# A macaron layer on eight cores: the weight quantiser's first pass over a strip is woven into the second pass over the strip before it

## The chip, the cores and the metric

The kernel runs on all 8 cores of one Trainium2 chip, one batch row on each core. The metric is the device time in microseconds (us) of the slowest core. A core has a matrix engine (PE), a vector engine (DVE), a scalar engine (ACT), GpSimd (POOL) and a sync engine (SP), each with an instruction stream of its own; the streams meet only at semaphores. Here SP, ACT and POOL also issue the transfers between the chip's memory (HBM) and the on-chip buffers.

## The reference: what is computed

A layer of three parts over x of 2048 x 2048 on each core: half a feed-forward block, an attention over the embedding axis, and half a feed-forward block again, each behind a layer norm. What matters here is how the feed-forward weights are prepared; both blocks share them:

```python
def ternary_quant(w_fp32, g=64):
    w = w_fp32.astype(jnp.bfloat16)
    w_g = w.reshape(-1, g)                       # groups of 64 along the input axis
    scale = jnp.clip(jnp.mean(jnp.abs(w_g), axis=-1, keepdims=True), 1e-08, None)
    q = jnp.clip(jnp.round(w_g / scale), -1, 1)
    w_hat = (q * scale).reshape(w.shape)
    return w + jax.lax.stop_gradient(w_hat - w)

gu = einsum('bsd,hd->bsh', x, ternary_quant(w_gate_up))   # w_gate_up: 16384 x 2048
h  = silu(gate) * up;  hn = rms_norm(h)
y  = einsum('bsh,dh->bsd', hn, ternary_quant(w_proj))     # w_proj: 2048 x 8192
x = x + 0.5 * ffn(layernorm(x)); x = x + attn(layernorm(x)); x = x + 0.5 * ffn(layernorm(x))
```

## The kernel before

Everything is written out by a small planner (`Prog`). `p.op` and `p.dma` append an instruction to the stream of one engine, with waits worked out from named buffers (`r=` what it reads, `w=` what it writes). An engine's stream is exactly the order in which these calls stand in the Python program. A transfer is issued from the stream named in `p.dma`: "po" is POOL, "sp" is SP. All transfers of the quantiser loop are issued from POOL. `p.barrier()` makes every engine wait for all the others.

The program loads x, casts the attention weights with transfers, runs the quantiser (lines 233 to 341), a barrier, and then the first feed-forward block, attention, and the second feed-forward block.

The quantiser handles 24 jobs in turn (`jobs`, line 250): 16 strips of w_gate_up ("gu") and 8 of w_proj ("wp"). A job is 16 tiles of 128 x 1024, `ec` = 0 to 15. Each job has two passes.

- **First pass** (lines 252 to 273), per tile: POOL issues the load of the tile with a cast from f32 to bf16 into one of 20 buffers `q_wt` (line 261); ACT takes the absolute value into one of two `q_aw` (line 262); two matmuls on PE add the group sums of the tile into PSUM banks P0 and P1, one for each half of the columns (line 267).
- **Between the passes** (line 275): two DVE instructions turn P0 and P1 into the scales `q_sbf`. All 16 tiles must have been added by then.
- **Second pass** (lines 280 to 341), per tile: two matmuls spread the scales over 128 partitions (banks P2 to P5, lines 286 and 295), two ACT copies bring them into one of four `q_Ssb` (lines 290 and 299), six DVE instructions compare the tile with plus and minus the threshold, subtract, and multiply with the scale (lines 304 to 327: two into `q_T`, three into `q_m`, and the last one, the product at line 325, into one of three `q_wh`), and POOL issues the store of `q_wh` to `s_wgu` or `s_wp` (lines 328 to 341).

So POOL's stream reads: 16 loads of job s, 16 stores of job s, 16 loads of job s+1, and so on. ACT's stream reads: 16 absolute values, 32 copies, 16 absolute values. The trace shows every transfer under line 127, the body of `p.dma`, and tells them apart by the tiles.

Of the kernel before, what the change touches and what calls it, by code (L numbers as in the profile page):

```python
# [10 lines left out]
AF = mybir.ActivationFunctionType  # L11
# [18 lines left out]
MS = {"sp": "msp", "pe": "mpe", "act": "mact", "dve": "mdve", "po": "mpo"}  # L30
# [125 lines left out]
def build(phases=None):  # L156
# [6 lines left out]
    p = Prog()  # L163
# [7 lines left out]
    wguT = nc.dram_tensor("wguT", [D, 2 * H], F32, kind="ExternalInput").ap()  # L171
    wpT = nc.dram_tensor("wpT", [H, D], F32, kind="ExternalInput").ap()
# [31 lines left out]
    P = [ps(f"P{i}", [128, 512], F32) for i in range(8)]  # L204
# [28 lines left out]
    if want_ffn and not SUB["noquant"]:  # L233
        with ExitStack() as qx:
            qsb = lambda nm, sh, dt: qx.enter_context(nc.sbuf_tensor(nm, sh, dt))
            ind16 = qsb("ind16s", [128, 512], BF16)
            sel16 = qsb("sel16s", [32, 2048], BF16)
            wt = [qsb(f"q_wt{i}", [128, 1024], BF16) for i in range(20)]
            aw = [qsb(f"q_aw{i}", [128, 1024], BF16) for i in range(2)]
            s_bf = qsb("q_sbf", [32, 1024], BF16)  # L240
            S_sb = [qsb(f"q_Ssb{i}", [128, 1024], BF16) for i in range(4)]
            m1 = [qsb(f"q_m1{i}", [128, 1024], BF16) for i in range(2)]
            m2 = [qsb(f"q_m2{i}", [128, 1024], BF16) for i in range(2)]
            Tp = [qsb(f"q_T{i}", [128, 1024], BF16) for i in range(2)]
            wh = [qsb(f"q_wh{i}", [128, 1024], BF16) for i in range(3)]

            p.dma("sp", ind16[:, :], ind16_d, w=("ind16",))
            p.dma("sp", sel16[:, :], sel16_d, w=("sel16",))

            jobs = [("gu", st) for st in range(16)] + [("wp", st) for st in range(8)]  # L250
            for sti, (kind, st) in enumerate(jobs):
                for ec in range(16):
                    wi = (sti * 16 + ec) % 20
                    wslot = f"q_wt{wi}"
                    if kind == "gu":
                        src = wguT[ec * 128:(ec + 1) * 128, st * 1024:(st + 1) * 1024]
                    else:
                        hg, dgq = st // 2, st % 2
                        hq = hg * 16 + ec
                        src = wpT[hq * 128:(hq + 1) * 128, dgq * 1024:(dgq + 1) * 1024]  # L260
                    p.dma("po", wt[wi][:, :], src, w=(wslot,))
                    p.op("act", lambda e, ec=ec, wi=wi:
                         e.activation(out=aw[ec % 2][:, :], in_=wt[wi][:, :],  # L263
                                      func=AF.Abs),
                         r=(wslot,), w=(f"q_aw{ec % 2}",))
                    for nn in range(2):
                        p.op("pe", lambda e, ec=ec, nn=nn:
                             e.matmul(P[nn][0:32, :], ind16[:, ec * 32:(ec + 1) * 32],  # L268
                                      aw[ec % 2][:, nn * 512:(nn + 1) * 512],
                                      start=(ec == 0), stop=(ec == 15)),  # L270
                             r=(f"q_aw{ec % 2}", "ind16"),
                             w=((f"P{nn}",) if ec in (0, 15) else ()),
                             inc=(MS["pe"] if nn == 1 else None))
                for nn in range(2):
                    p.op("dve", lambda e, nn=nn:
                         e.tensor_scalar(out=s_bf[:, nn * 512:(nn + 1) * 512],
                                         in0=P[nn][0:32, :], scalar1=1.0 / 64,
                                         scalar2=1e-8, op0=ALU.mult, op1=ALU.max),
                         r=(f"P{nn}",), w=("q_sbf",))
                for ec in range(16):  # L280
                    wi = (sti * 16 + ec) % 20
                    wslot = f"q_wt{wi}"
                    sslot, mslot, nslot, whs = (f"q_Ssb{ec % 4}", f"q_m1{ec % 2}",
                                                f"q_m2{ec % 2}", f"q_wh{ec % 3}")
                    p.op("pe", lambda e, ec=ec:
                         e.matmul(P[2 + ec % 2][:, :],  # L286
                                  sel16[:, ec * 128:(ec + 1) * 128],
                                  s_bf[:, 0:512], start=True, stop=True),
                         r=("q_sbf", "sel16"), w=(f"P{2 + ec % 2}",))
                    p.op("act", lambda e, ec=ec:  # L290
                         e.activation(out=S_sb[ec % 4][:, 0:512],  # L291
                                      in_=P[2 + ec % 2][:, :], func=AF.Copy),
                         r=(f"P{2 + ec % 2}",), w=(sslot,))
                    p.op("pe", lambda e, ec=ec:
                         e.matmul(P[4 + ec % 2][:, :],
                                  sel16[:, ec * 128:(ec + 1) * 128],
                                  s_bf[:, 512:1024], start=True, stop=True),
                         r=("q_sbf", "sel16"), w=(f"P{4 + ec % 2}",))
                    p.op("act", lambda e, ec=ec:
                         e.activation(out=S_sb[ec % 4][:, 512:1024],  # L300
                                      in_=P[4 + ec % 2][:, :], func=AF.Copy),
                         r=(f"P{4 + ec % 2}",), w=(sslot,))
                    tslot = f"q_T{ec % 2}"
                    p.op("dve", lambda e, ec=ec:
                         e.tensor_scalar(out=Tp[ec % 2][:, :], in0=S_sb[ec % 4][:, :],  # L305
                                         scalar1=THRC, scalar2=None, op0=ALU.mult),
                         r=(sslot,), w=(tslot,))
                    p.op("dve", lambda e, ec=ec, wi=wi:
                         e.tensor_tensor(out=m1[ec % 2][:, :], in0=Tp[ec % 2][:, :],  # L309
                                         in1=wt[wi][:, :], op=ALU.is_lt),  # L310
                         r=(tslot, wslot), w=(mslot,))
                    p.op("dve", lambda e, ec=ec:
                         e.tensor_scalar(out=Tp[ec % 2][:, :], in0=S_sb[ec % 4][:, :],  # L313
                                         scalar1=-THRC, scalar2=None, op0=ALU.mult),
                         r=(sslot,), w=(tslot,))
                    p.op("dve", lambda e, ec=ec, wi=wi:
                         e.tensor_tensor(out=m2[ec % 2][:, :], in0=Tp[ec % 2][:, :],  # L317
                                         in1=wt[wi][:, :], op=ALU.is_gt),
                         r=(tslot, wslot), w=(nslot,))
                    p.op("dve", lambda e, ec=ec:  # L320
                         e.tensor_tensor(out=m1[ec % 2][:, :], in0=m1[ec % 2][:, :],  # L321
                                         in1=m2[ec % 2][:, :], op=ALU.subtract),
                         r=(nslot,), w=(mslot,))
                    p.op("dve", lambda e, ec=ec:
                         e.tensor_tensor(out=wh[ec % 3][:, :], in0=m1[ec % 2][:, :],  # L325
                                         in1=S_sb[ec % 4][:, :], op=ALU.mult),
                         r=(mslot, sslot), w=(whs,))
                    if kind == "gu":
                        j0 = st * 8
                        dst = s_wgu[j0 * 128:(j0 + 8) * 128,  # L330
                                    ec * 128:(ec + 1) * 128].rearrange(
                                        "(j pp) c -> pp j c", pp=128)
                        srcap = wh[ec % 3][:, :].rearrange("pp (j c) -> pp j c", j=8)
                        p.dma("po", dst, srcap, r=(whs,), w=("s_wgu",),
                              sem="d_" + whs)
                    else:
                        hg, dgq = st // 2, st % 2
                        hq = hg * 16 + ec
                        row0 = (dgq * 64 + hq) * 128
                        p.dma("po", s_wp[row0:row0 + 128, :], wh[ec % 3][:, :],  # L340
                              r=(whs,), w=("s_wp",), sem="d_" + whs)
        p.barrier()
# [559 lines left out]
```

How the kernel before makes its waits and increments, by code:

```python
        def run(eng):  # L846
            for fn, waits, inc, n in p.streams[name]:
                for s, v in waits:
                    eng.wait_ge(sems[s], v)
                inst = fn(eng)
                if inc is not None:
                    inst.then_inc(sems[inc], n)
```

## Time and profile before

| what | value |
|---|---|
| time, median of 2 runs | 11763.86 us (11584.92 to 11942.81) |
| the profiled execution's own time | 10997.8 us |
| its span, slowest core (core 6) | 10995.2 us |
| spans of the eight cores | 10881.0 to 10995.2 us |
| DVE busy over the span | 2355.2 us (21%) |
| PE busy over the span | 8062.3 us (73%) |
| POOL busy over the span | 852.0 us (8%) |

The profiled execution is 766 us shorter than the median of the two runs shown; the rows of the trace are those of the profiled one. A busy share is an average over the stages: the quantiser, which stands in the first quarter of the span, has other limits than the matrix products behind it. A row of the timeline gives the start, the duration, the engine, the line, the operation, and, in square brackets, how long the engine had been idle and what ended that idle time.

### The profile page before, as it was taken

How to read it: one execution, taken by the hardware profiler on the slowest of the kernel's cores; microseconds unless marked ns; L12 is line 12 of the kernel's file. 1: busy time of each engine (PE TensorE's matmuls, PEld its weight loads, DVE VectorE, ACT ScalarE, POOL GpSimd, SP SyncE). 2: the span in 40 equal slices, each digit the busy share in tenths (PEclk: the TensorE clock that was granted, in tenths of full speed). 3: DMA queues.
4: the chain of work that ended last, by engine and by line, in shares of the span. 5: the costliest groups of instructions: out<-in, count | busy, mean ns of one | idle time of the engine just before them, and what ended most of it. 6: DMA issues, size and time to landing. Idle time of an engine off the chain costs nothing.

```text
span 10995.2 us, 105176 instructions; the slowest of 8 cores (10881.0 to 10995.2 us)
## 1 busy us (share of the span) xinstructions
PE 8062.3 (73%) x33472; PEld 3254.7 (30%) x33472; DVE 2355.2 (21%) x3705; ACT 1893.2 (17%) x2667; POOL 852.0 (8%) x1334
## 2 busy tenths in 40 slices
PE   0223333333499999899997779769789998899997
PEld 0000000000134434344443233334334443344443
DVE  0256556555400010200100110001220001200100
ACT  0233333333311100011102111220211100011100
POOL 0222222111000000000000111110000000000000
PEclk9755555555688999899999889889999999899998
DMA  9743443333122246322275222556322246322267
GB/s 144 90 84 77 85 87 76 86 87 88 39 75 84 91 139 202 112 91 92 92 206 152 69 81 94 183 172 176 115 74 92 92 137 194 124 92 92 85 200 223
DMA packets 811393, 1257.23 MB, mean 114 GB/s; under 512 B 302160, under 2 KB 482640, under 8 KB 806256
## 3 DMA queue, kind: packets, MB, share of 16 engines
q1 hardware_dynamic: 457296, 747.05, 22.2%
q0 software_dynamic: 187680, 352.41, 14.7%
q10 hardware_dynamic: 165888, 151.07, 4.3%
q8 instruction: 290, 4.75, 0.2%
q14 instruction: 239, 1.96, 0.1%
HBM read 1166.34 MB, written 251.66 MB: 129 GB/s over the span
## 4 chain that ended last, share of the span: by engine, by line
PE 59%; DVE 16%; DMA 10%; issue 10%; ACT 3%; POOL 1%; DVEq 1%; ACTq 0%; POOLq 0%; SPq 0%
PE P L478 17%; PE P L497 16%; PE P L575 15%; PE P L632 4%; DMA q_wt<-wguT 3%; DVE q_m L309 2%; DVE q_m L317 2%; DVE q_m L321 2%; PE P L813 2%; DVE q_T L313 2%; DVE q_T L305 2%; PE P L792 1%; DMA s_v<-a_vst 1%; DMA Wu_f<-s_h 1%; PE P L713 1%
## 5 line engine op out<-in xcount | busy, mean ns | idle before, releaser
L478 PE MATMUL P<-xn_f,Wg_f 128*128 128x512 bf16 x8192 | 1883.6, 388 | 133.0 <-DVE xn_f L428 133.0
L575 PE MATMUL P<-Wu_f,Wg_f 128*128 128x512 bf16 x8192 | 1822.8, 384 | 146.3 <-DMA Wu_f<-s_h 85.6
L497 PE MATMUL P<-xn_f,Wu_f 128*128 128x512 bf16 x8192 | 1851.8, 385 | 0.0
L268 PE MATMUL P<-q_aw,ind16s 128*32 128x512 bf16 x768 | 374.4, 590 | 1269.4 <-ACT q_aw L263 1268.6
L575 PEld LDWEIGHTS P<-Wu_f,Wg_f 128*128 128x128 bf16 x8192 | 806.1, 99 | 1168.7 <-issue 240.3
L478 PEld LDWEIGHTS P<-xn_f,Wg_f 128*128 128x128 bf16 x8192 | 792.1, 99 | 1214.7 <-issue 415.2
L497 PEld LDWEIGHTS P<-xn_f,Wu_f 128*128 128x128 bf16 x8192 | 811.4, 99 | 998.4 <-issue 137.3
L508 DVE TENSOR_TENSOR hst_f<-sgb_f,P 128x512 bf16<-128x512 bf16 x512 | 352.0, 687 | 3424.9 <-PE P L497 3399.0
L286 PE MATMUL P<-q_sbf,sel16s 32*128 32x512 bf16 x384 | 223.4, 582 | 699.7 <-ACT q_Ssb L291 657.9
L632 PE MATMUL P<-a_Wsl,a_xn 128*128 128x512 bf16 x2048 | 488.9, 400 | 130.9 <-DVE a_xn L428 66.1
L127 POOL DMA_DIRECT2D s_h<-hst_f x256 | 138.4, 541 | 5541.6 <-DVE hst_f L508 5465.7
L488 ACT ACTIVATE sgb_f<-P 128x512 bf16<-128x512 f32 x512 | 305.8, 597 | 1333.3 <-PE P L478 1333.2
L268 PEld LDWEIGHTS P<-q_aw,ind16s 128*32 128x32 bf16 x768 | 51.5, 101 | 1584.1 <-issue 1584.1
L263 ACT ACTIVATE q_aw<-q_wt 128x1024 bf16<-128x1024 bf16 x384 | 404.2, 1056 | 635.0 <-DMA q_wt<-wguT 395.5
L586 DVE TENSOR_TENSOR hst_f<-P,sgb_f 128x512 f32<-128x512 f32 x128 | 88.6, 692 | 1837.2 <-PE P L575 1825.2
L291 ACT ACTIVATE q_Ssb<-P 128x512 bf16<-128x512 f32 x384 | 228.9, 596 | 882.8 <-DVE q_wh L325 795.8
L632 PEld LDWEIGHTS P<-a_Wsl,a_xn 128*128 128x128 bf16 x2048 | 205.3, 101 | 416.7 <-issue 201.2
L127 POOL DMA_DIRECT2D s_wgu<-q_wh x256 | 228.5, 893 | 1285.3 <-DVE q_T L305 1190.6
L286 PEld LDWEIGHTS P<-q_sbf,sel16s 32*128 32x128 bf16 x384 | 39.0, 102 | 880.1 <-issue 879.7
L515 ACT ACTIVATE Msb_f<-hst_f 128x1024 bf16<-128x1024 bf16 x128 | 135.2, 1057 | 932.8 <-DVE hst_f L508 932.8
L515 ACT ACTIVATE h2b_f<-hst_f 128x1024 bf16<-128x1024 bf16 x128 | 135.2, 1057 | 930.8 <-DVE hst_f L508 930.8
L713 PE MATMUL P<-st_kb,st_qb 128*128 128x512 bf16 x1024 | 254.7, 405 | 51.8 <-ACT st_ats L755 27.4
(104 smaller groups left out, 4984.2 us busy)
## 6 DMA issues: line engine op xcount, KB each, us to landing
Wg_f<-s_wp SPq DMA_DIRECT2D x1024, 256.0 KB, 3.9
Wg_f<-s_wgu SPq DMA_DIRECT2D x256, 512.0 KB, 3.2
Wu_f<-s_wgu SPq DMA_DIRECT2D x256, 512.0 KB, 3.2
Wu_f<-s_h ACTq DMA_DIRECT2D x1024, 128.0 KB, 4.1
q_wt<-wguT POOLq DMA_DIRECT2D x256, 256.0 KB, 12.4
s_wgu<-q_wh POOLq DMA_DIRECT2D x256, 256.0 KB, 3.2
s_h<-hst_f POOLq DMA_DIRECT2D x256, 256.0 KB, 2.7
st_kb<-s_k SPq DMA_DIRECT2D x128, 512.0 KB, 5.1
```

Of the source, the lines that this page charges most:

```text
L127: return self.op(q, lambda e, a=dst, b=src: e.dma_start(out=a, in_=b), r=r, w=w, inc=self.dsem(sem), n=16)
L263: e.activation(out=aw[ec % 2][:, :], in_=wt[wi][:, :], func=AF.Abs),
L268: e.matmul(P[nn][0:32, :], ind16[:, ec * 32:(ec + 1) * 32], aw[ec % 2][:, nn * 512:(nn + 1) * 512], start=(ec == 0), stop=(ec == 15)),
L286: e.matmul(P[2 + ec % 2][:, :], sel16[:, ec * 128:(ec + 1) * 128], s_bf[:, 0:512], start=True, stop=True),
L478: e.matmul(pg[nn][:, :], Wg[j % 2][:, ec * 128:(ec + 1) * 128], xn[ec][:, nn * 512:(nn + 1) * 512], start=(ec == 0), stop=(ec == 15)),
L488: e.activation(out=sgb[:, nn * 512:(nn + 1) * 512], in_=pg[nn][:, :], func=getattr(AF, SUB["silu_fn"])),
L497: e.matmul(P[4 + nn][:, :], Wu[j % 2][:, ec * 128:(ec + 1) * 128], xn[ec][:, nn * 512:(nn + 1) * 512], start=(ec == 0), stop=(ec == 15)),
L508: e.tensor_tensor(out=hst[:, nn * 512:(nn + 1) * 512], in0=sgb[:, nn * 512:(nn + 1) * 512], in1=P[4 + nn][:, :], op=ALU.mult),
L515: e.activation(out=h2b[j % 2][:, :], in_=hst[:, :], func=AF.Square),
L575: e.matmul(P[d][:, :], Wp[j2 % 4][:, d * 128:(d + 1) * 128], hrd[j2 % 4], start=(j2 == 0), stop=(j2 == NJ - 1)),
L632: e.matmul(P[sl % 2][:, :], xn[ec][:, sl * 128:(sl + 1) * 128], Wsl[hh][:, (ec % 8) * 512: (ec % 8 + 1) * 512], start=(ec == 0), stop=(ec ...
L713: e.matmul(P[bank][:, :], qb[sc % 4][:, half * 128: half * 128 + 128], kb[sc % 4][:, fc * 512:(fc + 1) * 512], start=(sc == 0), stop=(sc = ...
```

## The change

The first pass becomes a helper `q_p1(sti, ec)`: the same load, absolute value and two matmuls for one tile of one job. The 16 tiles of job 0 are called ahead of the loop. In the loop the first pass no longer stands in front of the scales; instead the second pass of job `sti` calls the helper for tiles of job `sti + 1`: four of them (0 to 3) at the head of step `ec` = 0, one (`ec` + 3) at the head of each step `ec` = 1 to 12, none in steps 13 to 15, and none at all in the last job. The numbers of instructions, their shapes, the buffers and the banks are unchanged.

```diff
             jobs = [("gu", st) for st in range(16)] + [("wp", st) for st in range(8)]
+
+            def q_p1(sti, ec):
+                kind, st = jobs[sti]
+                wi = (sti * 16 + ec) % 20
+                wslot = f"q_wt{wi}"
...
+                p.dma("po", wt[wi][:, :], srcw, w=(wslot,))
+                p.op("act", lambda e, ec=ec, wi=wi:
+                     e.activation(out=aw[ec % 2][:, :], in_=wt[wi][:, :],
+                                  func=AF.Abs),
+                     r=(wslot,), w=(f"q_aw{ec % 2}",))
+                for nn in range(2):
+                    p.op("pe", lambda e, ec=ec, nn=nn:
+                         e.matmul(P[nn][0:32, :], ind16[:, ec * 32:(ec + 1) * 32],
+                                  aw[ec % 2][:, nn * 512:(nn + 1) * 512],
+                                  start=(ec == 0), stop=(ec == 15)),
...
+            for ec in range(16):
+                q_p1(0, ec)
             for sti, (kind, st) in enumerate(jobs):
-                for ec in range(16):
-                    wi = (sti * 16 + ec) % 20
-                    wslot = f"q_wt{wi}"
...
                 for ec in range(16):
+                    if sti + 1 < len(jobs):
+                        if ec == 0:
+                            for e2 in range(4):
+                                q_p1(sti + 1, e2)
+                        elif ec < 13:
+                            q_p1(sti + 1, ec + 3)
                     wi = (sti * 16 + ec) % 20
                     wslot = f"q_wt{wi}"
```

## Rows read from the trace of the kernel before

**Rows 1.** The page: its first line, and the shares by engine of part 4.
```profile
span 10995.2 us, 105176 instructions; the slowest of 8 cores (10881.0 to 10995.2 us)
...
PE 59%; DVE 16%; DMA 10%; issue 10%; ACT 3%; POOL 1%; DVEq 1%; ACTq 0%; POOLq 0%; SPq 0%
```

**Rows 2.** Table by stretch: from the first second pass to the last product, then the rest.
```profile
core 6: us, PE busy (x) PEld busy (x) DVE busy (x) ACT busy (x) POOL busy (x), PEclk, DMA share, GB/s
422.38:2821.72 2399.34, 776.57 (x1500) 125.42 (x1499) 1401.34 (x2350) 837.05 (x1134) 493.24 (x751) 0.51 0.39 83
2821.72:10995.20 8173.48, 7268.73 (x31936) 3126.57 (x31936) 952.10 (x1348) 1036.89 (x1514) 312.66 (x529) 0.93 0.39 123
```

**Rows 3.** Waits, 375 to 2835 us: waiter, whom for, us in total, times, longest.
```profile
POOL s_wgu L127 <- DVE q_T L305: 1190.6, 231, 47.9
DVE q_sbf L276 <- PE P L268: 1103.9, 24, 416.7
...
POOL s_wp L127 <- DVE q_T L305: 618.0, 117, 28.7
```

**Rows 4.** Timeline of one gu job's end and the next one's start, DVE.
```profile
1314.78 0.69 DVE L325 TENSOR_TENSOR q_wh<-q_m,q_Ssb 128x1024 bf16<-128x1024 bf16 x1 [0.17 <-DVE q_m L321]
1344.94 1.47 DVE L276 TENSOR_SCALAR q_sbf<-P 32x512 bf16<-32x512 f32 x2 [29.47 <-PE P L268]
1348.68 0.43 DVE L305 TENSOR_SCALAR q_T<-q_Ssb 128x1024 bf16<-128x1024 bf16 x1 [2.27 <-ACT q_Ssb L300]
```

**Rows 5.** Timeline of the same stretch: POOL, the first absolute value, its matmul pair.
```profile
1316.66 0.89 POOL L127 DMA_DIRECT2D s_wgu<-q_wh  x1 [3.87 <-issue]
1317.54 8.56 POOL L127 DMA_DIRECT2D q_wt<-wguT  x16
...
1323.38 1.06 ACT L263 ACTIVATE q_aw<-q_wt 128x1024 bf16<-128x1024 bf16 x1 [23.75 <-DMA q_wt<-wguT]
...
1324.58 1.01 PE L268 MATMUL P<-q_aw,ind16s 128*32 128x512 bf16 x2 [32.78 <-ACT q_aw L263]
1325.78 0.58 PE L268 MATMUL P<-q_aw,ind16s 128*32 128x512 bf16 x1 [0.19 <-ACT q_aw L263]
```

**Rows 6.** First load of a job alone, issue to landing: shortest and longest of 22.
```profile
DMA to landing us min/median/max: 4.7/4.7/4.7
...
DMA to landing us min/median/max: 6.5/6.5/6.5
```

**Rows 7.** Timeline, first step of a second pass: PE, DVE, then POOL.
```profile
1244.85 0.58 PE L286 MATMUL P<-q_sbf,sel16s 32*128 32x512 bf16 x1 [1.72 <-DVE q_sbf L276]
...
1246.98 0.43 DVE L305 TENSOR_SCALAR q_T<-q_Ssb 128x1024 bf16<-128x1024 bf16 x1 [2.27 <-ACT q_Ssb L300]
...
1250.57 0.69 DVE L325 TENSOR_TENSOR q_wh<-q_m,q_Ssb 128x1024 bf16<-128x1024 bf16 x1 [0.17 <-DVE q_m L321]
...
1251.89 0.91 POOL L127 DMA_DIRECT2D s_wgu<-q_wh  x1 [27.80 <-DVE q_T L305]
```

**Rows 8.** Timeline, two products in the midst of a second pass, DVE.
```profile
1267.67 0.69 DVE L325 TENSOR_TENSOR q_wh<-q_m,q_Ssb 128x1024 bf16<-128x1024 bf16 x1 [0.17 <-DVE q_m L321]
...
1271.86 0.69 DVE L325 TENSOR_TENSOR q_wh<-q_m,q_Ssb 128x1024 bf16<-128x1024 bf16 x1 [0.17 <-DVE q_m L321]
```

**Rows 9.** Timeline of one wp job's end and the next one's start: DVE, POOL, ACT.
```profile
2621.18 0.69 DVE L325 TENSOR_TENSOR q_wh<-q_m,q_Ssb 128x1024 bf16<-128x1024 bf16 x1 [0.17 <-DVE q_m L321]
...
2622.47 0.54 POOL L127 DMA_DIRECT2D s_wp<-q_wh  x1 [3.37 <-DVE q_wh L325]
...
2627.84 1.06 ACT L263 ACTIVATE q_aw<-q_wt 128x1024 bf16<-128x1024 bf16 x1 [21.36 <-DMA q_wt<-wpT]
```

**Rows 10.** DMA issues, 375 to 2835 us: count, KB each, median us to landing.
```profile
s_wgu<-q_wh POOLq DMA_DIRECT2D x256, 256.0 KB, 3.2
q_wt<-wguT POOLq DMA_DIRECT2D x249, 256.0 KB, 12.1
...
s_wp<-q_wh POOLq DMA_DIRECT2D x128, 256.0 KB, 2.3
```

More of the change, by code:

```diff
@@ L250, in build @@
             jobs = [("gu", st) for st in range(16)] + [("wp", st) for st in range(8)]
-            for sti, (kind, st) in enumerate(jobs):
-                for ec in range(16):
-                    wi = (sti * 16 + ec) % 20
-                    wslot = f"q_wt{wi}"
[L255 to L273, printed above, removed]
@@ new lines, in q_p1 @@
+            def q_p1(sti, ec):
+                kind, st = jobs[sti]
+                wi = (sti * 16 + ec) % 20
+                wslot = f"q_wt{wi}"
+                if kind == "gu":
+                    srcw = wguT[ec * 128:(ec + 1) * 128, st * 1024:(st + 1) * 1024]
+                else:
+                    hg, dgq = st // 2, st % 2
+                    hq = hg * 16 + ec
+                    srcw = wpT[hq * 128:(hq + 1) * 128, dgq * 1024:(dgq + 1) * 1024]
+                p.dma("po", wt[wi][:, :], srcw, w=(wslot,))
[8 more added lines that the diff above has]
+                                  start=(ec == 0), stop=(ec == 15)),
+                         r=(f"q_aw{ec % 2}", "ind16"),
+                         w=((f"P{nn}",) if ec in (0, 15) else ()),
+                         inc=(MS["pe"] if nn == 1 else None))
```

## The prediction

> **What bounds the kernel now.** I read the page first [rows 1]: PE carries 59% of the chain that ended last and DVE 16%. The table by stretch [rows 2] parts two stages: the 8173.48 us behind the quantiser, with PE busy for 7268.73 of them, which the change does not touch, and the quantiser's 2399.34 us, in which no engine is near full (DVE 1401.34, ACT 837.05). The waits of that stretch [rows 3] tell why: DVE waits 24 times, 1103.9 us in all, for the first pass's matmuls, and POOL waits for DVE again and again. One job's end and the next one's start show it [rows 4]: the last product starts at 1314.78, then DVE idles until 1344.94 and compares again at 1348.68. Within a second pass DVE is the bound: 4.19 us from product to product [rows 8].
>
> A job is thus 16 steps and one gap: from the last product's start to the first product's start of the next job it takes 1348.68 - 1314.78 = 33.90 us, and 1250.57 - 1246.98 = 3.59 us more from the first threshold to the first product [rows 4, 7], together 37.5.
>
> **What the change gains.** With the first pass done beforehand, the gap holds only the two scale instructions, the spreading matmul, the copies and the first four comparisons: 0.8 us to the end of the product and on, then 1348.68 - 1344.94 = 3.74, then 3.59 [rows 4, 7], 8.1 in all. If nothing else happened, 23 gaps would shrink by 29.4 us: a gain of 676 us. This is the most that can come of it.
>
> **What it costs: order.** No instruction is added, but each stream is in program order, and the new place of each helper call puts waits ahead of the work they were meant to run beside. Step `ec` now reads, on POOL: load (ec+3), store (ec); on ACT: absolute value (ec+3), copies (ec); on PE: first-pass pair (ec+3), spreading matmuls (ec). Follow step `ec`, 1 to 12:
>
> 1. POOL's load (ec+3) stands behind the store of step ec-1, and that store waits for DVE's product of ec-1. Its buffer, too, is the one that step ec-1 reads (16 tiles on, 3 ahead, 20 buffers), so even ahead of that store it would have to wait for that step's comparisons.
> 2. The absolute value waits for this load to land. Behind it in ACT's stream stand the copies of step ec; behind the pair in PE's stream stand the spreading matmuls of step ec.
> 3. DVE's step ec waits for those copies. Its product releases the store of ec, and with it the next load.
>
> So it is a ring: DVE, store, load, landing, absolute value, pair, spreading, copies, DVE, with one load in flight and nothing beside it. Every link has a row, since the old gap runs through the same links once a job:
>
> - Product start to the first absolute value: 1323.38 - 1314.78 = 8.6 us behind a gu store [rows 4, 5]; in it the store's issue is 0.89, the load starts at 1317.54 and lands some 5.8 later. The other 15 gaps behind a gu store run from 7.7 to 9.5. Behind a wp store the shortest is 2627.84 - 2621.18 = 6.7 [rows 9]; the longest of seven is 8.4, and I take 7.5. The landing itself was 4.7 to 6.5 for the 22 jobs' first loads [rows 6].
> - Absolute value to its pair: 1324.58 - 1323.38 = 1.20. Two matmuls take 1.01 where one takes 0.58 [rows 5], so they start 0.43 apart and the spreading matmul follows 0.85 after the first.
> - Spreading matmul to first threshold: 1246.98 - 1244.85 = 2.13. Threshold to product: 3.59 [rows 7].
>
> Sum: 8.6 + 1.20 + 0.85 + 2.13 + 3.59 = 16.4 us per step behind gu stores, 15.3 behind wp stores, in place of 4.19. The landing is what I know least, since a lone load is not in the trace: below it is bounded by the quickest store, 2.3, above by the median load of a burst, 12.1 [rows 10]. I take the first load of each job, which follows a store with DVE and ACT idle, as each load will now.
>
> The gap between jobs in the new order: the four loads of step 0 are issued behind the last store, so the chain is 8.6, three more absolute values at the burst's pace (1325.78 - 1324.58 = 1.2 each [rows 5]), and 7.77: 20.0 us (18.9 behind wp), and 8.1 ahead of the last job. The scales' two instructions lie beside the loads; without that cover they would cost 1.5 a job. Steps 13 to 15 have no helper call, and run at 4.19.
>
> **The sum**, from the first threshold at 422 to the last product at 2822 [rows 2]: 192 steps (16 jobs x 12) x 16.4 = 3149; 84 (7 x 12) x 15.3 = 1285; gaps 16 x 20.0 + 6 x 18.9 + 8.1 = 441; 84 plain steps x 4.19 = 352; the two ends 4. Together 5231, against 2399: 2832 us more. The work ahead of 422 is unchanged, since job 0's first pass stands where it stood, and so is what follows the barrier.
>
> On the profiled execution's own 10997.8 this gives 13,830. That execution is 766 below the median of the two runs shown; I put the difference on their median: 11,764 + 2,832 = about 14,600, 24% more. The likeliest case's own range: 0.9 us a step either way from the spread of the 23 gaps, on 276 steps, is 250, and some 50 for the other links; so 2,530 to 3,130 on top of a base between 10,998 and 11,943.
>
> One rule bears on the size of the landing. The Trainium skill, "DMA: Bandwidth & Descriptors", section "Anatomy of one DMA", fits a transfer from GpSimd at about 2.0 us plus its bytes at 436 GB/s. For the 512 KB read here I estimate from that page 3.2 us, and with it the sum would be some 700 less, towards the first rival below. The trace disagrees: the quickest first load took 4.7 [rows 6], and the measurement decides.
>
> **The rivals.**
>
> *The lone load is quick.* With no burst behind it, it lands as fast as a store, 2.3 us [rows 10], not 5.8. 276 x 3.5 = 966 less: about 13,630. For it: a store is the only lone transfer of this queue that the trace shows. Against: the first loads are lone as well when they start, and none took under 4.7 [rows 6].
>
> *The loads are slow.* Each takes the burst's median, 12.1: 276 x 6.3 = 1,740 more, about 16,340. For it: eight cores read at the same time. Against: 12.1 is a place in a queue of 16, and the queue now holds one load and one store.
>
> *The streams don't stall, so it is faster.* If the copies of step ec went ahead of the waiting absolute value, DVE would run on at 4.19 and the whole 676 us would be gained: 11,090, 6% faster. The place is ACT's stream at steps 1 to 12; it decides at 676 / 276 = 2.45 us of stall per step: below, faster; above, slower. Against: POOL's store starts 1.3 us behind the product's start in two rows and 1.9 in a third [rows 4, 5, 7, 9], never before it, and even with a load that lands at once a step would take 1.3 + 0.54 for the store's issue + 7.77 for the links = 9.6 us, a stall of 5.4. So only an engine that steps past a waiting instruction brings this case about. The Trainium skill, "TensorE: Matmul & The Clock Gate", in the table at its head, calls ScalarE's, VectorE's and GpSimd's queues strictly first in, first out, and PE's only partly so, with weight loads pulled ahead. By that page this rival cannot come about; no row here shows ACT with a blocked instruction and a ready one behind it.
>
> *It does only half of what it says.* The single loads are hidden, and only the four at step 0 stand in the open. The 23 gaps then shrink by some 18 us each and not 29: about 11,340, 3.6% faster. It needs the same overtaking, in steps 1 to 12 alone.
>
> *The gains and the stalls cancel.* Stalls of 2 to 3 us per step give 11,600 to 11,900. No combination of the links above comes to so little.
>
> **How the numbers follow.** The ring as summed: 0.82. The quick load: 0.07. The slow load: 0.05. Faster, by either way: 0.04. Cancelled: 0.02. Below 2% a measurement of this kernel can't be told from no change, which is the last case alone. Predicted: 14,600. The range goes from 13,400 (below the quick load's 13,630, and below the profiled execution's base with 2,530 on it, 13,528) to 15,100 (the upper base of 11,943 with 3,130 on it, 15,073); it leaves out the slow load and all that isn't slower. Slower 0.94, same 0.02, faster 0.04.
>
> **What would show it.** In the changed kernel's timeline: products in steps 1 to 12 some 16 us apart and in steps 13 to 15 4.2 apart; one load behind each store on POOL; landings of 5 to 6 us; ACT's largest wait before the absolute value, for the load, near 276 x 8 us; DVE's waits for the copies in place of the 1103.9 us before the scales; DVE's busy time and everything behind the barrier as before. It is wrong if copies appear ahead of an absolute value that still waits, or if the landing is far from 5.8.

## The result, and the profile after

The changed kernel is slower: the ratio of its time to that of the kernel before is 1.2297, with a 95% interval from 1.2231 to 1.2362. The medians over all their executions are 14175.21 us and, timed beside it, 11560.31 us: 2,615 us more. The profiled execution took 13470.44 us against 10997.8, with spans of 13468.6 and 10995.2 us. (Both kernels have executions in which the cores of one die, or of both, run at a lower granted clock and finish some per cent later; the ratio leaves these out, and where a kernel below was caught so, I read the length of its quantiser stage and the cores of the other die.)

The table by stretch, from the first threshold to the last product of the quantiser and from there to the end, is that of the slowest core of the changed kernel. (PEclk in the first of its rows is no reading of the clock; the last section says why.)

```profile
core 3: us, PE busy (x) PEld busy (x) DVE busy (x) ACT busy (x) POOL busy (x), PEclk, DMA share, GB/s
427.57:5341.27 4913.70, 737.13 (x1494) 106.94 (x1494) 1419.15 (x2350) 833.98 (x1130) 499.24 (x747) 1.00 0.22 40
5341.27:13468.60 8127.33, 7200.76 (x31936) 3097.28 (x31936) 952.29 (x1348) 1037.07 (x1514) 312.75 (x529) 0.94 0.40 124
```

The whole difference stands in the first row. The stage grew from 2399.34 [rows 2] to 4913.70, by 2514.4; the rest shrank by 46.2 and what lies ahead grew by 5.2, which makes the 2473.4 by which the spans differ. DVE, ACT and POOL are busy about as long as before: no work was added, only waiting.

The waits of the stage (300 to 5400 us; waiter, whom for, us in total, times, longest) say on whom:

```profile
DVE q_T L316 <- ACT q_Ssb L311: 3241.1, 300, 15.2
POOL s_wgu L127 <- DVE q_wh L336: 2642.9, 187, 50.4
ACT q_aw L264 <- DMA q_wt<-wguT: 2280.7, 229, 21.0
ACT q_aw L264 <- DMA q_wt<-wpT: 1149.7, 120, 21.1
POOL s_wp L127 <- DVE q_wh L336: 1129.5, 85, 17.7
...
DVE q_sbf L281 <- PE P L269: 418.3, 1, 418.3
```

DVE's 24 waits ahead of the scales, 1103.9 us [rows 3], have become one, that of job 0. (It was the longest before too, 416.7 us, and lay ahead of the stage; the 23 between jobs were 687 us.) In their place DVE waits 300 times for the copies, ACT 349 times for a load, POOL for the products: each engine of the ring waits for the one before it. One step of the second pass, as a timeline, shows the round:

```profile
2007.06 0.69 DVE L336 TENSOR_TENSOR q_wh<-q_m,q_Ssb 128x1024 bf16<-128x1024 bf16 x1 [0.17 <-DVE q_m L332]
2008.55 0.91 POOL L127 DMA_DIRECT2D s_wgu<-q_wh  x1 [13.37 <-DVE q_wh L336]
2009.45 0.55 POOL L127 DMA_DIRECT2D q_wt<-wguT  x1
2014.07 1.06 ACT L264 ACTIVATE q_aw<-q_wt 128x1024 bf16<-128x1024 bf16 x1 [10.70 <-DMA q_wt<-wguT]
...
2015.27 1.01 PE L269 MATMUL P<-q_aw,ind16s 128*32 128x512 bf16 x2 [12.91 <-ACT q_aw L264]
...
2016.21 0.60 PE L297 MATMUL P<-q_sbf,sel16s 32*128 32x512 bf16 x1
...
2016.97 0.60 ACT L302 ACTIVATE q_Ssb<-P 128x512 bf16<-128x512 f32 x1 [1.84 <-PE P L297]
2017.66 0.60 ACT L311 ACTIVATE q_Ssb<-P 128x512 bf16<-128x512 f32 x1
2018.36 0.43 DVE L316 TENSOR_SCALAR q_T<-q_Ssb 128x1024 bf16<-128x1024 bf16 x1 [10.60 <-ACT q_Ssb L311]
```

Read from top to bottom, each row starts when the one above it has done: product, store, load, absolute value, pair, spreading, copies, threshold. While one works the others idle: 13.37 us on POOL, 10.70 on ACT, 12.91 on PE, 10.60 on DVE. At the end of a job, where the helper is not called, the products are 4.31 us apart, and then the four loads of step 0 stand in the open until 2125.74:

```profile
2105.77 0.69 DVE L336 TENSOR_TENSOR q_wh<-q_m,q_Ssb 128x1024 bf16<-128x1024 bf16 x1 [0.17 <-DVE q_m L332]
...
2110.08 0.69 DVE L336 TENSOR_TENSOR q_wh<-q_m,q_Ssb 128x1024 bf16<-128x1024 bf16 x1 [0.17 <-DVE q_m L332]
2110.69 1.45 DVE L281 TENSOR_SCALAR q_sbf<-P 32x512 bf16<-32x512 f32 x2
2125.74 0.43 DVE L316 TENSOR_SCALAR q_T<-q_Ssb 128x1024 bf16<-128x1024 bf16 x1 [13.60 <-ACT q_Ssb L311]
```

The stage's DMA issues (430 to 5200 us) give the median landing of loads that are, but for the four of each step 0, alone in their queue behind one store:

```profile
s_wgu<-q_wh POOLq DMA_DIRECT2D x256, 256.0 KB, 3.3
q_wt<-wguT POOLq DMA_DIRECT2D x236, 256.0 KB, 4.9
q_wt<-wpT POOLq DMA_DIRECT2D x124, 256.0 KB, 4.5
```

Before, the medians of the bursts were 12.1 [rows 10]. A load now lands in well under half the time, and the kernel is slower, because nothing runs beside it.

### The profile page after: what moved, and what is told of

It is laid out like the page before. It is cut to its first block, busy times and chain, and to the rows that moved or that the text cites. A ratio compares the mean times of both kernels' runs of the same rounds, so it can differ in the third digit from the quotient of the medians.

```text
span 13468.6 us, 104173 instructions; the slowest of 8 cores (13374.9 to 13468.6 us)
## 1 busy us (share of the span) xinstructions
PE 7958.7 (59%) x33472; PEld 3207.2 (24%) x33472; DVE 2373.2 (18%) x3705; ACT 1894.2 (14%) x2667; POOL 860.2 (6%) x1334
## 4 chain that ended last, share of the span: by engine, by line
PE 50%; DMA 17%; DVE 14%; issue 10%; ACT 7%; POOL 1%; DVEq 1%; ACTq 0%; POOLq 0%; SPq 0%
PE P L489 13%; PE P L508 13%; PE P L586 11%; DMA q_wt<-wguT 7%; DMA q_wt<-wpT 4%; PE P L643 3%; ACT q_aw L264 2%; PE P L269 2%; DVE q_m L328 2%; DVE q_m L320 2%; DVE q_m L332 2%; DMA Wu_f<-s_h 2%; DVE q_wh L336 2%; PE P L824 2%; ACT q_Ssb L311 1%
## 5 line engine op out<-in xcount | busy, mean ns | idle before, releaser
L489 PE MATMUL P<-xn_f,Wg_f 128*128 128x512 bf16 x8192 | 1844.0, 382 | 133.1 <-DVE xn_f L439 133.1
L508 PE MATMUL P<-xn_f,Wu_f 128*128 128x512 bf16 x8192 | 1809.9, 379 | 0.0
L316 DVE TENSOR_SCALAR q_T<-q_Ssb 128x1024 bf16<-128x1024 bf16 x384 | 163.3, 425 | 3241.1 <-ACT q_Ssb L311 3241.1
L336 DVE TENSOR_TENSOR q_wh<-q_m,q_Ssb 128x1024 bf16<-128x1024 bf16 x384 | 266.0, 693 | 68.9 <-DVE q_m L332 68.6
L320 DVE TENSOR_TENSOR q_m<-q_T,q_wt 128x1024 bf16<-128x1024 bf16 x384 | 265.8, 692 | 67.1 <-DVE q_T L316 67.1
L328 DVE TENSOR_TENSOR q_m<-q_T,q_wt 128x1024 bf16<-128x1024 bf16 x384 | 265.9, 692 | 40.0
```

The source lines that it names most:

```text
L489: e.matmul(pg[nn][:, :], Wg[j % 2][:, ec * 128:(ec + 1) * 128], xn[ec][:, nn * 512:(nn + 1) * 512], start=(ec == 0), stop=(ec == 15)),
L508: e.matmul(P[4 + nn][:, :], Wu[j % 2][:, ec * 128:(ec + 1) * 128], xn[ec][:, nn * 512:(nn + 1) * 512], start=(ec == 0), stop=(ec == 15)),
```

## The experiments

The theory: a ring of about 15 us closes over one DVE step, by two links that must both be there, the load behind the last store on POOL, and the copies behind a waiting absolute value on ACT. The rivals: the transfers themselves are the bound (A), or the store in front of each load is the one thing that costs (B). The table holds what was read from each trace, on one core: the stage's length, and the means, worked out from the starts of its 384 products, of the distance between products in steps 1 to 12 of the first 23 jobs and over 22 gaps between jobs (without the one ahead of the last job, which is 8.1 us in the changed kernel).

| kernel | stage, us | steps 1 to 12 | gap |
|---|---|---|---|
| before | 2399.3 | 4.2 | 37.9 |
| changed | 4913.7 | 14.9 (gu 15.2, wp 14.2) | 19.6 |
| stores from SP | 3842.8 | 11.6 | 12.1 |
| loads one step earlier | 2878.6 | 7.5 | 19.4 |
| absolute value behind the copies | 2788.9 | 7.6 | 8.2 |
| the same, one tile later | 2117.5 | 5.5 | 8.2 |
| loads alone moved | 1769.1 | 4.3 | 9.7 |
| absolute value deferred | 1740.5 | 4.3 | 8.1 |
| before, first load alone | 2449.5 | 4.2 | 40.0 |

**Stores from SP.** The store leaves POOL's stream.

```diff
-                        p.dma("po", dst, srcap, r=(whs,), w=("s_wgu",),
+                        p.dma("sp", dst, srcap, r=(whs,), w=("s_wgu",),
...
-                        p.dma("po", s_wp[row0:row0 + 128, :], wh[ec % 3][:, :],
+                        p.dma("sp", s_wp[row0:row0 + 128, :], wh[ec % 3][:, :],
```

> The changed kernel, with the stores of the second pass issued from SP and not from POOL, so that a load no longer stands behind the store of the step before it. Ring theory (DVE, store, load, landing, absolute value, pair, spreading, copies, DVE, one load in flight): the load now waits only for the fourth DVE instruction of the step before; by the changed kernel's rows that is some 2.5 us earlier a step, so steps of 12.5 us in place of 15.0, 276 x 2.5 = 690 less, about 12,780 us. Rival A (the transfers themselves are the bound: one load after the other through one queue): steps stay at 15, 13,470. Rival B (only the store in front of the load costs; without it the loads run ahead): steps fall to 4.2 to 8, below 11,600.

Steps took 11.6 us, and the slowest core of the other die 12396.3 us (the whole execution 13187.7). This is neither 15 (A) nor 4.2 to 8 (B): the ring is still there, shorter by one link. By how much can be read off the timelines of POOL, DVE, SP (its queue is SPq) and ACT:

```profile
2014.16 0.53 POOL L127 DMA_DIRECT2D q_wt<-wguT  x1 [11.18 <-DVE q_m L328]
...
2014.59 0.69 DVE L336 TENSOR_TENSOR q_wh<-q_m,q_Ssb 128x1024 bf16<-128x1024 bf16 x1 [0.17 <-DVE q_m L332]
2015.42 0.36 SPq L127 DMA_DIRECT2D s_wgu<-q_wh  x1
...
2018.21 1.06 ACT L264 ACTIVATE q_aw<-q_wt 128x1024 bf16<-128x1024 bf16 x1 [7.31 <-DMA q_wt<-wguT]
```

The load starts 0.43 us ahead of the product (2014.59 - 2014.16) where it started 2.39 behind it (2009.45 - 2007.06): 2.8 us. The expectation of 2.5 had this link. It missed another one in the strips of w_gate_up: the load's median landing fell from 4.9 to 4.0 us. 2.8 + 0.9 = 3.7, and the gu steps fell by 15.2 - 11.6 = 3.6. In the strips of w_proj the landing stayed (4.5 and 4.4) and the steps fell by 14.2 - 11.7 = 2.5, as expected. The store now comes from another engine and also 1.26 us behind the load (2015.42 - 2014.16), where it came 0.90 ahead of it; which of the two quickens the gu load is not shown.

**The absolute value behind the copies.** The helper is cut in two, `q_ld` (the load) and `q_ab` (absolute value and pair). POOL's stream stays as it was; `q_ab` moves behind the copies of the same step.

```diff
...
                         elif ec < 13:
-                            q_p1(sti + 1, ec + 3)
+                            q_ld(sti + 1, ec + 3)
...
                          r=(f"P{4 + ec % 2}",), w=(sslot,))
+                    if sti + 1 < len(jobs):
+                        if ec == 0:
+                            for e2 in range(4):
+                                q_ab(sti + 1, e2)
+                        elif ec < 13:
+                            q_ab(sti + 1, ec + 3)
```

> The changed kernel, with the absolute value and the pair of a tile moved from the head of the step to behind the step's copies; loads and stores stay where they are on POOL. Ring theory: the copies of step ec no longer wait for the load of ec+3, only those of ec+1 do, so the ring of 14.9 us now spans two DVE steps: 7.5 us a step, the quantiser near 2,800 us, about 11,350 us in all, 3 to 4% above the kernel before. Rival A (the transfers are the bound): 15 us a step, 13,470. Rival B (the store in front of the load): unchanged too, 13,470, since POOL's stream is the same.

11372.3 us. Products on DVE now come in twos:

```profile
2022.92 0.69 DVE L348 TENSOR_TENSOR q_wh<-q_m,q_Ssb 128x1024 bf16<-128x1024 bf16 x1 [0.17 <-DVE q_m L344]
...
2027.31 0.69 DVE L348 TENSOR_TENSOR q_wh<-q_m,q_Ssb 128x1024 bf16<-128x1024 bf16 x1 [0.17 <-DVE q_m L344]
...
2038.23 0.69 DVE L348 TENSOR_TENSOR q_wh<-q_m,q_Ssb 128x1024 bf16<-128x1024 bf16 x1 [0.17 <-DVE q_m L344]
```

4.39 and 10.92 us: two steps in 15.3, and 7.6 a step in the mean. The ring has its old length and carries two steps. Rivals A and B both fall here, since the transfers and POOL's stream are the same as in the changed kernel, and 2,125 us of the stage are gone.

**The load one step earlier.** The mirror: `q_ab` stays at the head, the load is issued a step sooner. This takes a 21st tile buffer; one of the four `q_Ssb` was given up for it.

```diff
                         if ec == 0:
-                            for e2 in range(4):
-                                q_p1(sti + 1, e2)
+                            for e2 in range(5):
+                                q_ld(sti + 1, e2)
+                            for e2 in range(4):
+                                q_ab(sti + 1, e2)
                         elif ec < 13:
-                            q_p1(sti + 1, ec + 3)
+                            if ec < 12:
+                                q_ld(sti + 1, ec + 4)
+                            q_ab(sti + 1, ec + 3)
```

> The changed kernel, with each load issued one step earlier (21 tile buffers, three copies' buffers in place of four); absolute values and pairs stay at the head of their step. The mirror of the run that moved the absolute values back: now the load moves ahead. Ring theory: a ring of 15 us spans two DVE steps from this side as well, 7.5 us a step, about 11,350 us. A rival left by the first runs (what counts is only that the absolute value stands ahead of the copies on ACT, not how far ahead the load is): 15 us a step, 13,470.

7.5 us a step. Of this kernel I read the stage alone: its time was 12205.81 us, but the part behind the quantiser, which the edit does not touch, took 8540 us on the core read, against 8127 in the changed kernel. The stage's 2878.6 us, with the 430.3 ahead of it and those 8127 behind it, come to an estimated 11,436. The ring can be stretched at either link, with the same effect per step.

**One tile later still.** `q_ab(sti + 1, ec + 2)` behind the copies of step ec, in place of ec + 3 (three tiles at step 0, steps 1 to 13).

> As the run with the absolute value behind the step's copies, but for the tile before: the ring now spans three DVE steps. Ring theory: 15 / 3 = 5 us a step, 276 x 2.5 = 690 less than with two steps, about 10,650 us on an undisturbed die. If something other than the ring were left at 7.5 us a step, 11,350.

5.5 us a step and 10692.5 us on the other die's slowest core (the whole execution 11424.85). A third of the ring would be 5.0, and steps 2 to 12 have a mean of 5.1. The rest is step 1, 10.5 in the mean: its copies stand behind the three absolute values of step 0. 14.9, 7.5, 5.5 us for a ring over one, two and three steps is the ring's mark; a bound by transfers would not fall so.

**The loads alone.** One part of the change: the loads go where the changed kernel has them; absolute values and pairs stay in front of their own job's scales.

```diff
             for ec in range(16):
-                q_p1(0, ec)
+                q_ld(0, ec)
             for sti, (kind, st) in enumerate(jobs):
+                for ec in range(16):
+                    q_ab(sti, ec)
...
```

> One part of the change alone: the loads are issued where the changed kernel issues them, but the absolute values and pairs stand in front of their own job's scales, as in the kernel before. Ring theory: nothing that DVE needs stands behind a load, so steps are 4.2 us; the 16 absolute values start when the copies of the last step are done, four steps ahead of the job's end, and the gap from the last product to the first falls from 37.5 to some 13 us: 560 us less than the kernel before, about 10,400 us, ratio 0.95. Rival A (the transfers are the bound, 7 us each from product to landing): 12 steps of 7 us a job, no better than 10,950 and up to 11,700. Rival B (the store in front of the load): still slow, over 13,000.

Steps of 4.3 us and gaps of 9.7; 10350.4 us on the other die's slowest core (the whole execution 10907.99). The comparison with the kernel before gave no interval. The loads in their new place, each behind a store, cost nothing by themselves. ACT and DVE at the end of a job:

```profile
1086.80 0.60 ACT L318 ACTIVATE q_Ssb<-P 128x512 bf16<-128x512 f32 x1
1087.29 1.99 ACT L269 ACTIVATE q_aw<-q_wt 128x1024 bf16<-128x1024 bf16 x2
...
1103.42 1.06 ACT L269 ACTIVATE q_aw<-q_wt 128x1024 bf16<-128x1024 bf16 x1 [0.17 <-ACT q_aw L269]
...
1102.53 0.69 DVE L343 TENSOR_TENSOR q_wh<-q_m,q_Ssb 128x1024 bf16<-128x1024 bf16 x1 [0.17 <-DVE q_m L339]
1105.43 1.46 DVE L288 TENSOR_SCALAR q_sbf<-P 32x512 bf16<-32x512 f32 x2 [2.20 <-PE P L274]
```

The copies of the last steps are done four steps ahead of DVE, so the 16 absolute values run from 1087.29 on beside DVE's last steps, and DVE waits 2.20 us where it waited 29.47 [rows 4]. I expected a gap of 13 us: I had the absolute values 1.2 us apart, and they took 1.07 here, one behind the other, which is 2 of the 3.3 us.

**The absolute value deferred.** The loads as in the changed kernel; `q_ab` for tile ec - 1 behind the copies of step ec, and the last tile too in step 15.

```diff
...
+                    if sti + 1 < len(jobs):
+                        if ec > 0:
+                            q_ab(sti + 1, ec - 1)
+                        if ec == 15:
+                            q_ab(sti + 1, 15)
```

> The changed kernel's loads, with the absolute value and the pair of tile ec-1 behind the copies of step ec (the last two in step 15), so three steps and more lie between a load and what waits for it. Ring theory: steps of 4.2 us and a gap of 8.1 us, the whole 676 us gained: about 10,290 us, ratio 0.94. Rival A (the transfers are the bound): no better than 10,950. Rival B: over 13,000.

> The kernel with the deferred absolute values once more, for its ratio to the kernel before: steps of 4.2 us and gaps of 8 us, 676 us less than before, about 10,290 us, ratio 0.94.

> The kernel with the deferred absolute values, timed a third time beside the kernel before, for an interval of the ratio: 0.94, from the 660 us that its quantiser stage is shorter.

It was run in three comparisons. The profiled execution of the first took 10651.98 us, with 10310.3 on one die's slowest core; those of the last two took 10347.07 and 10339.47 us, where the fastest executions of the kernel before in the same comparisons took 10969.41 and 10972.92: 0.943 and 0.942. An interval did not come out of any of them. The stage shows the gain without one:

```profile
core 0: us, PE busy (x) PEld busy (x) DVE busy (x) ACT busy (x) POOL busy (x), PEclk, DMA share, GB/s
441.57:2182.11 1740.54, 739.29 (x1500) 103.44 (x1500) 1421.58 (x2350) 804.71 (x1134) 513.47 (x747) 0.50 0.64 113
```

DVE is busy for 1421.58 of 1740.54 us, its steps are 4.3 us and its gaps 8.1. This is 658.8 us less than in the kernel before, of the 676 that the prediction named as the most there is. Its stage is the shortest of those here, and its idea is the change's own.

**The first load alone, in the kernel before.** This measures the landing by itself: the second load of a job waits until the first has landed.

```diff
-                    p.dma("po", wt[wi][:, :], src, w=(wslot,))
+                    first = f"q_wt{(sti * 16) % 20}"
+                    p.dma("po", wt[wi][:, :], src, w=(wslot,),
+                          r=((first,) if ec == 1 else ()))
```

> The disputed cost by itself, in the kernel before: the second load of a job is issued only when the first has landed, so the first load of each job is alone behind the last store, as every load of the changed kernel is. Theory (the 15 loads that follow it in the burst slow the first one): the first load lands in 4.6 to 4.9 us in place of 4.7 to 6.5 (5.6 in the mean), and the time grows by some 4 us x 23 = 90, to about 11,050 us. Rival (the first load of a job is slow for a reason of the place, after a long second pass): it stays near 5.6.

The longest and the shortest landing of the first load, of 23 jobs on core 4:

```profile
DMA to landing us min/median/max: 5.2/5.2/5.2
...
DMA to landing us min/median/max: 3.7/3.7/3.7
```

The mean of these 23 is 4.6 us; that of the same loads on core 6 of the kernel before is 5.6, with a range from 4.7 to 6.5 [rows 6]. But core 4 is the quickest here and core 6 the slowest there. Over all eight cores the means are 4.9 (4.6 to 5.5) and 5.4 (5.1 to 5.6): behind a wp store 4.1 in place of 5.1, behind a gu store only 5.3 in place of 5.5. So the loads behind a load delay it, by half a microsecond in the mean; the first loads behind a gu store stay near where the rival had them. The stage is 50 us longer on core 4, not 90. The slowest core of the other die took 11045.2 us (the whole execution 12091.34).

## Why the prediction was right, point by point

- **What bounds it, and the most that can be gained.** Confirmed: the last gap, the one with no loads in it, is 8.1 us, as summed, and the kernel with the deferred absolute values gains 659 of the 676.
- **The order and the ring.** Confirmed link by link by the timeline of one step, and by the two runs that stretch it from either side. In none of the 276 steps of core 3 did a copy on ACT start ahead of the absolute value in front of it: the rival by which the streams don't stall fell, and with it the half-way one.
- **The size.** The stage was summed at 5,231 and took 4,914. The terms: 192 steps at 15.2 in place of 16.4 (2,918, not 3,149); 84 at 14.2 in place of 15.3 (1,193, not 1,285); the gaps, 22 of 19.6 and one of 8.1, 439, not 441; the 84 plain steps at 4.2 to 4.3, some 360, not 352.
- **The mis-sized link** is the one from the product to the absolute value: 8.6 us behind gu stores and 7.5 behind wp stores in the sum, 7.3 and 6.3 in the mean of the steps (2014.07 - 2007.06 = 7.0 in the step above). The others were 1.20, 0.94, 2.15 and 3.59, against 1.20, 0.85, 2.13 and 3.59. I took it from the first load of a job, and named the landing as what I knew least, but I read that load as a lone one, and it is the head of a burst. Of the 1.3 us behind gu stores, 0.4 is the load's earlier start behind the product (2.4 in the mean, where the row I used had 2.76), and 0.9 its landing. The burst explains only a part of that landing: without it, the kernel before has 5.3 in place of 5.5 behind gu stores and 4.1 in place of 5.1 behind wp stores, where the changed kernel has 4.7 and 4.2 (means over eight cores). So behind wp stores the burst accounts for the difference, and behind gu stores for a small part of it; what makes the rest, no run shows (the last section has landings by the loop's pace).
- **A sign that was mis-stated.** I named ACT's wait for the load as near 8 us a step. It is 10.70 in the step above, since it begins while DVE still works on the step before.
- **The rival of the quick load** had a grain of this, but neither its 2.3 us nor the 3.2 us from "DMA: Bandwidth & Descriptors", section "Anatomy of one DMA", of the Trainium skill came about: 4.9 and 4.5 are the medians, and even with the store out of the way it was 4.0. The rival of the slow load fell too.
- **The base.** I put the difference on the median shown, 11,764; beside the changed kernel the kernel before had a median of 11,560. So 14,600 was 425 too high: some 204 by the base and 318 by the sum of the stage (2,832 where it grew by 2,514), less about 100, because the medians differ by 2,615 and so by more than the stage. That last part is luck. So is some of the closeness of the ratio, forecast at 1.24: on the 10,997.8 of the profiled execution the same 2,832 would have been 1.26.

The range held the time, and the sign and the mechanism were right.

## What to carry to other kernels

When a pass is woven into the loop of another, write down each engine's stream and ask of every instruction that waits for a transfer what stands behind it: a look-ahead of three tiles is worth nothing if the load is issued behind the last step's store and used ahead of this step's work. Count how many steps lie between the issue and the first instruction that waits; the time of a step is the ring's length over that number, until the busiest engine takes over. Here a prefetch and a consumer that comes late, with the same buffers and the same instructions, turned +23% into a gain of almost 6% (by the fastest executions; the gain has no interval).

## What the runs showed of the hardware that I had not expected

A load's landing depends on what else is in flight. In means over eight cores, the first load of a job took 5.4 us at the head of a burst and 4.9 alone. The loads of steps 1 to 12 behind gu stores took 4.7 in the changed kernel and 4.0 with the stores issued from SP, behind them in time; behind wp stores it was 4.2 in both. And the same loads land later the faster the loop runs: behind gu stores 4.7 us at 15.0 us a step, 4.9 at 7.7 (absolute value behind the copies) and 5.1 at 4.3 (absolute value deferred), where the next load is issued before the last has landed. Whether the core's own transfers or those of the other cores make the difference is not shown.

A table can show a granted clock that is no reading. In the changed kernel core 3 shows 1.00 (2.4 GHz) over the stage, in the table of the section on the result, and core 6 shows 0.50 (1.2 GHz):

```profile
427.57:5341.27 4913.70, 754.58 (x1557) 111.26 (x1556) 1419.22 (x2350) 864.97 (x1149) 500.10 (x748) 0.50 0.22 40
```

From the first matmul of a pair to the spreading matmul behind it took 0.94 us on core 3 (2015.27 to 2016.21) and 0.95 on core 6:

```profile
2014.89 1.01 PE L269 MATMUL P<-q_aw,ind16s 128*32 128x512 bf16 x2 [12.82 <-ACT q_aw L264]
2015.84 0.60 PE L297 MATMUL P<-q_sbf,sel16s 32*128 32x512 bf16 x1
```

Both have 1.01 us a pair, as the kernel before has with 0.51 over its stage [rows 2, 5]. The trace of core 3 has no entry of the clock ahead of 5349.6 us, and the table counts a time without an entry as 1.00; that of core 6 has 0.50 from 430.6 us on. So the two cores differ in the record, and no difference of their clocks is shown.
